# Attention pieces on a Trainium2 core: stacked rows written straight from SBUF to SBUF instead of by way of DRAM

## The chip, the cores and the metric

One NeuronCore of a Trainium2 chip runs the whole program. The metric is device time in microseconds (us) of one execution; the time before is the median of three runs. Engines are called PE (TensorE), DVE (VectorE), ACT (ScalarE), POOL (GpSimd) and SP (SyncE, which only issues transfers here).

## What is computed

The reference is a small audio tower: a patch tokenizer, two attention layers and two mixtures of experts over 16 sequences of 250 tokens with 256 features. The change lies in the first attention layer alone. It has 16 heads of 16 features, a causal mask and a bias that depends on the distance of two tokens:

```python
q = split_heads(x @ Wq + bq); k = split_heads(x @ Wk + bk); v = split_heads(x @ Wv + bv)
scores = jnp.einsum('bhid,bhjd->bhij', q, k)
rel = jnp.einsum('bhid,pd->bhip', q, rel_key)
rel_idx = jnp.clip(j - i + p - 1, 0, p - 1)
bias = jnp.take_along_axis(rel, ..., axis=3)
logits = jnp.where(causal, (scores + bias) * scale, -jnp.inf)
attn = jax.nn.softmax(logits, axis=-1)
out = jnp.einsum('bhij,bhjd->bhid', attn, v)
```

## The kernel before

The program is a row of stages with barriers between them: tokens, attention (`stage_attention`, lines 325 to 845), routed experts, linear attention, gated experts. Attention runs from about 107 to 683 us of the profiled span.

**Pieces.** q and k are needed in nearly float32 precision, but the products run in bf16. So POOL splits each (`split`, L493) into three bf16 pieces of falling size, `qp[0..2]` and `kp[0..2]`, each 128 partitions (16 features d times 8 head groups h) by 2 x 256 columns. One product of heads contracts over 96 rows at once: six slots of 16 features. The slot tables `Q_SLOTS, K_SLOTS = (0, 1, 0, 1, 2, 0), (1, 1, 0, 0, 0, 2)` say which piece of q meets which piece of k. These 96-row operands are `qs` and `ks` (three copies each, `FRONTS`), and the table of relative keys has the same form in `rels`. Features lie across partitions in the pieces, heads in the columns of the stacks, so data has to change partition: it goes through DRAM tensors `q_pieces` and `k_pieces`. `store(m)` (L452) writes six slots of q and six of k for sequence m, 12 transfers of 128 KB, and `restack(m)` (L460) waits for all 12 and loads two stacks of 768 KB.

**Relative bias.** For sequence s, PE multiplies q by `rels` (`rel_in`, L738), ACT and DVE copy the result to `ts[0]` and `ts[1]` (first 128 queries, the rest). `spill(s, tile)` (L465) stores it to the DRAM tensor `rel_t` (1 MB for tile 0, 2 MB for tile 1), `shift(s, tile)` (L472) loads it back with each row moved by one step (1 MB, 2 MB), into `bias0` (one copy) and `bias1` (two). `largest` on DVE (L565) adds it to the scores and takes the maximum; it waits for `b_loaded[0]` ahead of unit 0 and for `b_loaded[1]` ahead of unit 4 of each sequence.

**Order.** A sequence is 12 units of PE work: four of four heads, eight of two. During units 1 to 6 of sequence n the relative products of n+1 are made, at unit 9 and 10 the projections of q and k of n+3. All transfers of the stage stand in one hand-written order on SP's queue (L478 to L489):

```python
for n in range(-1, B - 1):
    if n + 2 < B: store(n + 2)
    spill(n + 1, 0)
    if n + 2 < B: restack(n + 2)
    shift(n + 1, 0)
    spill(n + 1, 1)
    shift(n + 1, 1)
```

In the text `spill0`, `shift0`, `spill1`, `shift1` are those calls for tile 0 and 1, and a round is one pass of this loop.

Of the kernel before, what the change touches and what calls it, by code (L numbers as in the profile page):

```python
# [19 lines left out]
BF16 = mybir.dt.bfloat16  # L20
# [5 lines left out]
B, S, D = 16, 250, 256  # L26
# [298 lines left out]
def stage_attention(nc, io, H, mv, rstd, ident):  # L325

    with Stage(nc, "at") as st:
# [6 lines left out]
        rels = sb("rels", [PIECE_ROWS, RELC], BF16)  # L334
# [6 lines left out]
        qd = nc.dram_tensor("q_pieces", (6, HD, HEADS, QP), BF16).ap()  # L341
        kd = nc.dram_tensor("k_pieces", (6, HD, HEADS, QP), BF16).ap()
# [6 lines left out]
        q_split, k_split, stored, stacked = sem("q_split"), sem("k_split"), sem("stored"), sem("stacked")  # L349
# [20 lines left out]
        def preclear():  # L370
            pool = nc.gpsimd
            pool.memset(bias1[0][:, :, 0:P - 1, :], -MASKED).then_inc(cleared, 1)
            for i in range(FRONTS):
                pool.memset(v1[i][:, :, :], 0.0).then_inc(cleared, 1)
            for t in qp + kp:
                pool.memset(t[:, :, S:QP], 0.0).then_inc(cleared, 1)
            pool.wait_ge(cleared, 10)
            for i in range(FRONTS):
                pool.memset(v1[i][:, :, 0:HEADS * VC].rearrange("p t (h c) -> p t h c", c=VC)[:, :, :, HD:VC], 1.0).then_inc(cleared, 1)
            pool.wait_ge(w_loaded, 16 * 4)  # L380
            split_high(pool, wh[:, :, :, :], w[:, :, :, :]).then_inc(w_split, 1)
            pool.wait_ge(w_split, 1)
            split_low(pool, wl[:, :, :, :], w[:, :, :, :], wh[:, :, :, :]).then_inc(w_split, 1)
            pool.wait_ge(rel_loaded, 16)
            pool.tensor_copy(relh[:, :], rel[:, :]).then_inc(consts, 1)
            pool.wait_ge(consts, 1)
            pool.tensor_tensor(rest[:, :], rel[:, :], relh[:, :], ALU.subtract).then_inc(consts, 1)
            pool.wait_ge(consts, 2)
            pool.tensor_copy(relm[:, :], rest[:, :]).then_inc(consts, 1)
            pool.wait_ge(consts, 3)  # L390
            pool.tensor_tensor(rel2[:, :], rest[:, :], relm[:, :], ALU.subtract).then_inc(consts, 1)
            pool.wait_ge(consts, 4)
            pool.tensor_copy(rels[0:2 * HD, :], relm[0:2 * HD, :]).then_inc(consts, 1)
            pool.wait_ge(consts, 5)
            pool.tensor_copy(rels[4 * HD:6 * HD, :], rel2[4 * HD:6 * HD, :]).then_inc(consts, 1)
            pool.wait_ge(consts, 6)
            pool.tensor_copy(rels[2 * HD:4 * HD, :], relh[2 * HD:4 * HD, :]).then_inc(consts, 1)
            pool.wait_ge(consts, 7)
            pool.tensor_copy(rels[4 * HD:5 * HD, :], relh[4 * HD:5 * HD, :]).then_inc(consts, 1)

        with Stage(nc, "aw") as weights:
            w = weights.sb("w", [P, DK, 4, D])
            rel, rest, rel2 = (weights.sb(n, [PIECE_ROWS, RELC]) for n in ("rel", "rest", "rel2"))
            relh, relm = (weights.sb(n, [PIECE_ROWS, RELC], BF16) for n in ("relh", "relm"))
            stage_tokens(nc, io, H, mv, preload, preclear)
# [42 lines left out]
        with nc.Block() as block:  # L448

            @block.sync  # L450
            def _(sp):
                def store(m):  # L452
                    for pieces, dram, slots, done in ((qp, qd, Q_SLOTS, q_split), (kp, kd, K_SLOTS, k_split)):
                        sp.wait_ge(done, 4 * (m + 1))
                        since(sp, stacked, 16 * 2 * m)
                        for i, piece in enumerate(slots):
                            sp.dma_start(dram[i].rearrange("d (h g) x -> (d h) (g x)", g=G), pieces[piece][:, :, :].rearrange("p g x -> p (g x)")).then_inc(stored, 16)

                def restack(m):
                    sp.wait_ge(stored, 16 * 12 * (m + 1))  # L460
                    since(sp, scored, (m - FRONTS + 1) * UNITS)
                    for stack, dram in ((qs, qd), (ks, kd)):
                        sp.dma_start(stack[m % FRONTS].rearrange("p h x -> p (h x)"), dram.rearrange("i d h x -> (i d) (h x)")).then_inc(stacked, 16)
# [14 lines left out]
                store(0)  # L478
                restack(0)
                sp.wait_ge(padded, 16 * 2)  # L480
                for n in range(-1, B - 1):
                    if n + 2 < B:
                        store(n + 2)
                    spill(n + 1, 0)
                    if n + 2 < B:
                        restack(n + 2)
                    shift(n + 1, 0)
                    spill(n + 1, 1)
                    shift(n + 1, 1)  # L489

            @block.gpsimd
            def _(pool):
                def split(m, lin, pieces, made, done):  # L493

                    pool.wait_ge(made, G * (m + 1))
                    since(pool, stored, 16 * 12 * m)
# [199 lines left out]
            def _(pe):  # L696
# [38 lines left out]
                def rel_in(s, j):  # L735

                    tile, hs = heads(j)
                    if j == 0:  # L738
                        pe.wait_ge(stacked, 16 * 2 * (s + 1))
# [80 lines left out]
                pe.wait_ge(consts, 8)  # L820
# [1131 lines left out]
def layout(i):  # L1952
# [18 lines left out]
    io["at_rel"] = np.tile(a["L0_attn_rel_key"][RELC:2 * RELC].T, (6, 1))  # L1971
# [33 lines left out]
```

## Time and profile before

| | before |
|---|---|
| median of 3 runs | 3213.19 us (3210.93 to 3215.33) |
| the profiled execution, own time | 3207.36 us |
| its span | 3205.5 us |
| mean granted TensorE clock | 0.964 of full |
| PE busy | 2978.2 us, 93% of the span |
| DVE / ACT / POOL busy | 62% / 34% / 11% |
| DRAM read / written | 143.08 MB / 115.23 MB |

The page cuts the span into 40 slices of 80 us; attention is slices 2 to 9. SP's row shows only the time in which a transfer is issued, not how long it takes; "us to landing" is from issue until its semaphore is full. A transfer waits in the rings of the 16 DMA engines behind those issued before it.

### The profile page before, as it was taken

Reading aid. Unit: us, or ns where it says so; the run is one execution under the profiler, and the core shown is the slowest. Engines: PE = TensorE matmul, PEld = TensorE weight load, DVE = VectorE, ACT = ScalarE, POOL = GpSimd, SP = SyncE. Lnnn points to the kernel's source line nnn. Section 1 sums busy time; section 2 is a strip of 40 time slices with the busy share of each in tenths; the row PEclk is TensorE's granted clock in tenths of the full one; section 3 lists DMA queues with packets and bytes.
Section 4 is the critical chain, followed back from the end, with each engine's and each line's share of the span. In section 5 each row is a group of like instructions: output and inputs, shape, how many; then the busy total and the mean of one; then the engine's idle time right before and its main releaser. Section 6 shows DMA issues by size and latency. Waiting matters only on the chain. (4 is left out here: it accounts for less than half of the span.)

```text
span 3205.5 us, 53453 instructions
## 1 busy us (share of the span) xinstructions
PE 2978.2 (93%) x17968; PEld 2601.4 (81%) x17968; DVE 1991.4 (62%) x4781; ACT 1104.7 (34%) x1987; POOL 352.8 (11%) x350
## 2 busy tenths in 40 slices
PE   8689889869999949999996999999999999999998
PEld 7588888768888848888884788888888888888887
DVE  6456556555454437777767667676666667666665
ACT  1176767652222214343432223222222222222222
POOL 2222222100000022222211001010100001010100
PEclk9799999989999979999998999999999999999999
DMA  1499999930000046566651000000000000000000
GB/s 55 125 287 284 278 290 279 280 118 1 1 1 0 1 114 143 144 151 146 148 118 66 0 0 26 0 26 0 26 0 13 13 0 26 0 26 0 0 25 26
DMA packets 141727, 259.79 MB, mean 81 GB/s; under 512 B 8607, under 2 KB 101740, under 8 KB 136846
## 3 DMA queue, kind: packets, MB, share of 16 engines
q1 hardware_dynamic: 141614, 258.34, 28.7%
q8 instruction: 64, 1.05, 0.1%
q14 instruction: 49, 0.40, 0.0%
HBM read 143.08 MB, written 115.23 MB: 81 GB/s over the span
## 5 line engine op out<-in xcount | busy, mean ns | idle before, releaser
L1930 PE MATMUL gm_down<-gm_w,gm_hh 128*125 128x512 f32 x2048 | 722.3, 395 | 5.4 <-DVE gm_hl L68 5.4
L1892 ACT ACTIVATE gm_hid<-gm_up,gm_b 128x500 f32<-128x500 f32 x512 | 347.1, 678 | 990.9 <-PE gm_up L1921 937.7
L1931 PE MATMUL gm_down<-gm_w,gm_hl 128*125 128x256 f32 x2048 | 576.1, 281 | 0.0
L1930 PEld LDWEIGHTS gm_down<-gm_w,gm_hh 128*125 128x125 f32 x2048 | 379.8, 185 | 102.8 <-DVE gm_hl L68 9.9
L1921 PE MATMUL gm_up<-gm_xh,gm_w1h 128*128 x1024 | 403.8, 394 | 13.0 <-ACT gm_hid L1892 11.3
L1921 PE MATMUL gm_up<-gm_xl,gm_w1h 128*128 x1024 | 401.9, 392 | 0.0
L1921 PE MATMUL gm_up<-gm_xh,gm_w1l 128*128 x1024 | 400.1, 391 | 0.0
L1931 PEld LDWEIGHTS gm_down<-gm_w,gm_hl 128*125 128x125 f32 x2048 | 381.5, 186 | 2.9
L68 DVE TENSOR_TENSOR gm_hl<-gm_hid,gm_hh 128x500 fp32r<-128x500 f32 x512 | 347.8, 679 | 17.5
L1870 DVE SCALAR_TENSOR_TENSOR H<-gm_down,gm_gate,H 125x256 f32 x256 | 122.2, 481 | 374.4 <-PE gm_down L1931 374.4
L64 DVE CAST gm_hh<-gm_hid 128x500 fp32r<-128x500 f32 x512 | 242.3, 473 | 101.1 <-ACT gm_hid L1892 93.6
L1446 ACT ACTIVATE fe_phi<-fe_phi_ps 128x500 f32<-128x500 f32 x256 | 149.7, 585 | 294.1 <-PE fe_phi_ps L1500 294.1
L1921 PEld LDWEIGHTS gm_up<-gm_xh,gm_w1h 128*128 128x128 f32 x1024 | 194.3, 190 | 57.3 <-ACT gm_hid L1892 15.4
L1921 PEld LDWEIGHTS gm_up<-gm_xh,gm_w1l 128*128 128x128 f32 x1024 | 194.6, 190 | 41.2
L575 DVE CUSTOM_DVE_ANT_0 at_prob<-at_score,at_bias 128x250 f32<-128x250 f32 (+1 forms) x512 | 154.9, 350 | 111.8 <-DMA at_bias<-rel_t 58.9
L1921 PEld LDWEIGHTS gm_up<-gm_xl,gm_w1h 128*128 128x128 f32 x1024 | 194.3, 190 | 36.0
L1348 DVE TENSOR_TENSOR fe_att<-fe_att_ps,fe_causal 125x375 f32<-125x375 f32 x256 | 135.7, 530 | 129.7 <-PE fe_att_ps L1507 129.1
L666 ACT ACTIVATE at_prob<-at_prob,at_nmax 128x250 f32<-128x250 f32 (+1 forms) x512 | 195.8, 448 | 51.9 <-DVE at_nmax L575 51.9
L68 POOL TENSOR_TENSOR gm_w1l<-gm_raw,gm_w1h 128x2048 fp32r<-128x2048 f32 x8 | 36.7, 4591 | 1189.7 <-ACT gm_w1h L1899 1189.6
L1097 ACT ACTIVATE rt_hid<-rt_up,rt_b 128x500 f32<-128x500 f32 x128 | 86.8, 678 | 213.3 <-PE rt_up L1118 213.3
L1517 PE MATMUL fe_av_ps<-fe_att,fe_vone 125*128 125x250 f32 x512 | 154.9, 384 | 0.9 <-DVE fe_att L1348 0.7
L1500 PE MATMUL fe_phi_ps<-fe_stk,fe_wst 80*128 80x500 f32 x256 | 118.6, 464 | 39.3 <-DMA fe_stk<-z_pieces 39.3
(280 smaller groups left out, 6076.2 us busy)
## 6 DMA issues: line engine op xcount, KB each, us to landing
rel_t<-at_ts SPq DMA_DIRECT2D x16, 2048.0 KB, 14.7
fe_stk<-z_pieces SPq DMA_DIRECT2D x16, 2048.0 KB, 16.1
at_bias<-rel_t SPq DMA_DIRECT2D x16, 2000.0 KB, 8.4
rel_t<-at_ts SPq DMA_DIRECT2D x16, 1024.0 KB, 9.9
at_bias<-rel_t SPq DMA_DIRECT2D x16, 1024.0 KB, 9.2
gm_raw<-in_gm_w SPq DMA_DIRECT2D x16, 1024.0 KB, 5.0
q_pieces<-at_qp SPq DMA_DIRECT2D x96, 128.0 KB, 7.2
k_pieces<-at_kp SPq DMA_DIRECT2D x96, 128.0 KB, 6.2
```

The costliest lines, as they stand in the source:

```text
L64: return eng.tensor_copy(high, x)
L68: return eng.tensor_tensor(low, x, high.bitcast(F32), ALU.subtract)
L575: v.tensor_tensor_reduce(out=prob[U % 3][:, cols], in0=score[U % 2][:, cols], in1=bias, scale=1.0, scalar=3.0e38, op0=ALU.add, op1=ALU.min ...
L666: last = nc.scalar.activation(p, p, ACT.Exp, bias=nmax[:, U % 3, i:i + 1], scale=-1.0)
L1348: nc.vector.tensor_tensor(att[h % 2][0:ROWS, :], att_ps[h % 2][0:ROWS, 0:S + ROWS], causal[0:ROWS, :], ALU.mult).then_inc(masked, 1)
L1446: nc.scalar.activation(phi[h % 2][:, :, :], phi_ps[h % 2][:, 0:2 * S].rearrange("p (c t) -> p c t", c=2), ACT.Exp).then_inc(exped, 1)
L1517: nc.tensor.matmul(av_ps[qt % 2][:, 0:S], vone[s][0:ROWS, 0, qt, head], att[h % 2][0:ROWS, 0:S], start=(hl == 0), stop=False)
L1870: nc.vector.scalar_tensor_tensor(row, down[t][0:ROWS, D:2 * D], g, row, ALU.mult, ALU.add).then_inc(low_added, 1)
L1892: nc.scalar.activation(hid[f % 2][:, :], up[f % 4][:, 0:CHUNK], ACT.Relu, bias=b1[:, ds(e, 1), f:f + 1].rearrange("p a f -> p (a f)")).the ...
L1921: last = nc.tensor.matmul(up[f % 4][:, 0:CHUNK], w[:, kk, cols], x[:, kk, tok], start=(i == 0), stop=(i == len(terms) - 1))
L1930: nc.tensor.matmul(down[t][0:ROWS, :], hh[:, f, rows], w2[:, f, :, :].rearrange("p a d -> p (a d)"), start=(f == 0), stop=False)
L1931: last = nc.tensor.matmul(down[t][0:ROWS, 0:D], hl[:, f, rows], w2h[:, f, :], start=False, stop=(f == FT - 1))
```

## The change

The DRAM tensors, the semaphore `stored`, `store` and `restack` go. `stack(m)` takes their place: 12 transfers of 128 KB, each from a piece (128 partitions) to 16 partitions of `qs` or `ks` that are six apart (`i:PIECE_ROWS:slots`), so that row 6d+i holds feature d of slot i. Both operands of each product have their 96 rows in the new order. `rels` is made the same way: POOL splits 16 rows once, and six transfers of 8 KB place them. `stack(m)` stands where `store` stood, ahead of `spill0`, and has `restack`'s wait on `scored` ahead of its first transfer; POOL's `split` waits for `stacked` instead of `stored`.

```diff
--- before.py
+++ after.py
@@ -331,22 +331,20 @@
         wh, wl = sb("wh", [P, DK, 4, D], R32), sb("wl", [P, DK, 4, D], R32)
         bq, bk = sb("bq", [P, G]), sb("bk", [P, G])
         bv, bo = sb("bv", [P, D]), sb("bo", [P, D])
-        rels = sb("rels", [PIECE_ROWS, RELC], BF16)
+        rels, relp = sb("rels", [PIECE_ROWS, RELC], BF16), [sb(f"relp{i}", [HD, RELC], BF16) for i in range(3)]
         bias0 = sb("bias0", [P, HP2, P, 2])
         bias1 = [sb(f"bias1{i}", [P, HP2, S, 2]) for i in range(2)]
         v1 = [sb(f"v1{i}", [P, 2, V1W]) for i in range(FRONTS)]
         qp = [sb(f"qp{i}", [P, G, QP], BF16) for i in range(3)]
         kp = [sb(f"kp{i}", [P, G, QP], BF16) for i in range(3)]
         skews = [Skew(nc, f"rel_t{t}", P * (t + 1)) for t in range(2)]
-        qd = nc.dram_tensor("q_pieces", (6, HD, HEADS, QP), BF16).ap()
-        kd = nc.dram_tensor("k_pieces", (6, HD, HEADS, QP), BF16).ap()
 
         loaded, w_loaded, w_split, cleared, padded, consts = (sem(n) for n in ("loaded", "w_loaded", "w_split", "cleared", "padded", "consts"))
         rel_loaded, h_biased = sem("rel_loaded"), sem("h_biased")
         xn_done, xt_mm, xt_evac, x_low = sem("xn_done"), sem("xt_mm"), sem("xt_evac"), sem("x_low")
         q_mm, k_mm, v_mm = sem("q_mm"), sem("k_mm"), sem("v_mm")
         q_lin, k_lin, v_evac = sem("q_lin"), sem("k_lin"), sem("v_evac")
-        q_split, k_split, stored, stacked = sem("q_split"), sem("k_split"), sem("stored"), sem("stacked")
+        q_split, k_split, stacked, rel_stacked = sem("q_split"), sem("k_split"), sem("stacked"), sem("rel_stacked")
         t_mm, t_act, t_dve = sem("t_mm"), sem("t_act"), sem("t_dve")
         t_stored, b_loaded = [sem(f"t{t}_stored") for t in range(2)], [sem(f"b{t}_loaded") for t in range(2)]
         scored, maxed, exped = sem("scored"), sem("maxed"), sem("exped")
@@ -382,26 +380,17 @@
             pool.wait_ge(w_split, 1)
             split_low(pool, wl[:, :, :, :], w[:, :, :, :], wh[:, :, :, :]).then_inc(w_split, 1)
             pool.wait_ge(rel_loaded, 16)
-            pool.tensor_copy(relh[:, :], rel[:, :]).then_inc(consts, 1)
+            pool.tensor_copy(relp[0][:, :], rel[:, :]).then_inc(consts, 1)
             pool.wait_ge(consts, 1)
-            pool.tensor_tensor(rest[:, :], rel[:, :], relh[:, :], ALU.subtract).then_inc(consts, 1)
+            pool.tensor_tensor(rest[:, :], rel[:, :], relp[0][:, :], ALU.subtract).then_inc(consts, 1)
             pool.wait_ge(consts, 2)
-            pool.tensor_copy(relm[:, :], rest[:, :]).then_inc(consts, 1)
+            pool.tensor_copy(relp[1][:, :], rest[:, :]).then_inc(consts, 1)
             pool.wait_ge(consts, 3)
-            pool.tensor_tensor(rel2[:, :], rest[:, :], relm[:, :], ALU.subtract).then_inc(consts, 1)
-            pool.wait_ge(consts, 4)
-            pool.tensor_copy(rels[0:2 * HD, :], relm[0:2 * HD, :]).then_inc(consts, 1)
-            pool.wait_ge(consts, 5)
-            pool.tensor_copy(rels[4 * HD:6 * HD, :], rel2[4 * HD:6 * HD, :]).then_inc(consts, 1)
-            pool.wait_ge(consts, 6)
-            pool.tensor_copy(rels[2 * HD:4 * HD, :], relh[2 * HD:4 * HD, :]).then_inc(consts, 1)
-            pool.wait_ge(consts, 7)
-            pool.tensor_copy(rels[4 * HD:5 * HD, :], relh[4 * HD:5 * HD, :]).then_inc(consts, 1)
+            pool.tensor_tensor(relp[2][:, :], rest[:, :], relp[1][:, :], ALU.subtract).then_inc(consts, 1)
 
         with Stage(nc, "aw") as weights:
             w = weights.sb("w", [P, DK, 4, D])
-            rel, rest, rel2 = (weights.sb(n, [PIECE_ROWS, RELC]) for n in ("rel", "rest", "rel2"))
-            relh, relm = (weights.sb(n, [PIECE_ROWS, RELC], BF16) for n in ("relh", "relm"))
+            rel, rest = (weights.sb(n, [HD, RELC]) for n in ("rel", "rest"))
             stage_tokens(nc, io, H, mv, preload, preclear)
         stage_rstd(nc, "r0", mv, rstd)
         xn, xh, xl = sb("xn", [P, 2, D]), sb("xh", [P, DK, S], R32), sb("xl", [P, DK, S], R32)
@@ -449,18 +438,16 @@
 
             @block.sync
             def _(sp):
-                def store(m):
-                    for pieces, dram, slots, done in ((qp, qd, Q_SLOTS, q_split), (kp, kd, K_SLOTS, k_split)):
+                slots = len(Q_SLOTS)
+
+                def stack(m):
+
+                    since(sp, scored, (m - FRONTS + 1) * UNITS)
+                    for dst, pieces, order, done in ((qs, qp, Q_SLOTS, q_split), (ks, kp, K_SLOTS, k_split)):
                         sp.wait_ge(done, 4 * (m + 1))
-                        since(sp, stacked, 16 * 2 * m)
-                        for i, piece in enumerate(slots):
-                            sp.dma_start(dram[i].rearrange("d (h g) x -> (d h) (g x)", g=G), pieces[piece][:, :, :].rearrange("p g x -> p (g x)")).then_inc(stored, 16)
-
-                def restack(m):
-                    sp.wait_ge(stored, 16 * 12 * (m + 1))
-                    since(sp, scored, (m - FRONTS + 1) * UNITS)
-                    for stack, dram in ((qs, qd), (ks, kd)):
-                        sp.dma_start(stack[m % FRONTS].rearrange("p h x -> p (h x)"), dram.rearrange("i d h x -> (i d) (h x)")).then_inc(stacked, 16)
+                        for i, piece in enumerate(order):
+                            sp.dma_start(dst[m % FRONTS][i:PIECE_ROWS:slots, :, :].rearrange("d (h g) x -> d h (g x)", g=G),
+                                         pieces[piece][:, :, :].rearrange("p g x -> p (g x)")).then_inc(stacked, 16)
 
                 def spill(s, tile):
                     done = 6 * s + (2 if tile == 0 else 6)
@@ -475,15 +462,16 @@
                     since(sp, maxed, (s - 1) * 2 * HEADS + HEADS if tile == 0 else (s - 1) * 2 * HEADS)
                     sp.dma_start(dst.rearrange("p a j h -> p a (j h)"), skews[tile].shifted(keys)).then_inc(b_loaded[tile], 16)
 
-                store(0)
-                restack(0)
+                sp.wait_ge(consts, 4)
+                for i, piece in enumerate(K_SLOTS):
+                    sp.dma_start(rels[i:PIECE_ROWS:slots, :], relp[piece][:, :]).then_inc(rel_stacked, 16)
+                stack(0)
                 sp.wait_ge(padded, 16 * 2)
                 for n in range(-1, B - 1):
                     if n + 2 < B:
-                        store(n + 2)
+                        since(sp, stacked, 16 * 2 * slots * (n + 2))
+                        stack(n + 2)
                     spill(n + 1, 0)
-                    if n + 2 < B:
-                        restack(n + 2)
                     shift(n + 1, 0)
                     spill(n + 1, 1)
                     shift(n + 1, 1)
@@ -493,7 +481,7 @@
                 def split(m, lin, pieces, made, done):
 
                     pool.wait_ge(made, G * (m + 1))
-                    since(pool, stored, 16 * 12 * m)
+                    since(pool, stacked, 16 * 12 * m)
                     parts = [t[:, :, 0:S] for t in pieces]
                     nc.gpsimd.tensor_copy(parts[0], lin[:, :, :]).then_inc(done, 1)
                     pool.wait_ge(done, 4 * m + 1)
@@ -736,7 +724,7 @@
 
                     tile, hs = heads(j)
                     if j == 0:
-                        pe.wait_ge(stacked, 16 * 2 * (s + 1))
+                        pe.wait_ge(stacked, 16 * 12 * (s + 1))
                     if j % 2:
                         pe.wait_ge(t_act, 6 * s + (j + 1) // 2)
                     else:
@@ -817,7 +805,7 @@
                     q_in(m)
                     k_in(m)
                     v_in(m)
-                pe.wait_ge(consts, 8)
+                pe.wait_ge(rel_stacked, 16 * 6)
                 for j in range(UNITS):
                     rel_in(0, j)
                 xt_in(2)
@@ -1968,7 +1956,7 @@
         io[f"at_b{k}"] = by_row(a[f"L0_attn_b{k}"]).reshape(G, P).T
     for k in "vo":
         io[f"at_b{k}"] = a[f"L0_attn_b{k}"][None]
-    io["at_rel"] = np.tile(a["L0_attn_rel_key"][RELC:2 * RELC].T, (6, 1))
+    io["at_rel"] = a["L0_attn_rel_key"][RELC:2 * RELC].T
     io["rt_wr"], io["rt_br"] = a["L0_ffn_router_w"].T, a["L0_ffn_router_b"][None]
     io["rt_ids"] = np.arange(E0, dtype=np.float32)[None]
     io["rt_own"] = np.repeat(np.eye(E0, dtype=np.float32), H0, 1)
```

**A round of SP's queue.** The rows are SP's instructions for one pass of the loop (the round that makes the bias of the third sequence and the stacks of the fourth). `at_` is the attention stage's prefix, 128x512 is partitions by elements. Before:

```order
L457 DMA q_pieces<-at_qp 128x512 [waits at_stacked,at_q_split]
L457 DMA q_pieces<-at_qp 128x512 x5
L457 DMA k_pieces<-at_kp 128x512 [waits at_stacked,at_k_split]
L457 DMA k_pieces<-at_kp 128x512 x5
L470 DMA rel_t<-at_ts 1024x1x256 [waits at_b0_loaded,at_t_dve,at_t_act]
L463 DMA at_qs<-q_pieces 96x4096 [waits at_scored,at_stored]
L463 DMA at_ks<-k_pieces 96x4096
L476 DMA at_bias<-rel_t 128x8x256 [waits at_maxed,at_t0_stored]
L470 DMA rel_t<-at_ts 1024x1x512 [waits at_b1_loaded,at_t_dve,at_t_act]
L476 DMA at_bias<-rel_t 128x8x500 [waits at_maxed,at_t1_stored]
```

And of the change:

```order
L449 DMA at_qs<-at_qp 16x8x512 [waits at_q_split,at_scored,at_stacked]
L449 DMA at_qs<-at_qp 16x8x512 x5
L449 DMA at_ks<-at_kp 16x8x512 [waits at_k_split]
L449 DMA at_ks<-at_kp 16x8x512 x5
L457 DMA rel_t<-at_ts 1024x1x256 [waits at_b0_loaded,at_t_dve,at_t_act]
L463 DMA at_bias<-rel_t 128x8x256 [waits at_maxed,at_t0_stored]
L457 DMA rel_t<-at_ts 1024x1x512 [waits at_b1_loaded,at_t_dve,at_t_act]
L463 DMA at_bias<-rel_t 128x8x500 [waits at_maxed,at_t1_stored]
```

The two stack loads between `spill0` and `shift0` are gone, the 12 transfers ahead of `spill0` now end in the stacks, and the wait on `at_scored` has moved ahead of them.

**SP's queue at the start of the stage.** Before:

```order
L457 DMA q_pieces<-at_qp 128x512 [waits at_q_split]
L457 DMA q_pieces<-at_qp 128x512 x5
L457 DMA k_pieces<-at_kp 128x512 [waits at_k_split]
L457 DMA k_pieces<-at_kp 128x512 x5
L463 DMA at_qs<-q_pieces 96x4096 [waits at_stored]
L463 DMA at_ks<-k_pieces 96x4096
```

And of the change:

```order
L467 DMA at_rels<-at_relp 16x256 [waits at_consts]
L467 DMA at_rels<-at_relp 16x256 x5
L449 DMA at_qs<-at_qp 16x8x512 [waits at_q_split]
L449 DMA at_qs<-at_qp 16x8x512 x5
L449 DMA at_ks<-at_kp 16x8x512 [waits at_k_split]
L449 DMA at_ks<-at_kp 16x8x512 x5
```

Six small transfers for `rels` stand ahead of the first stacks, and the first relative product no longer has a second round trip behind the 12 transfers.

## Rows read from the trace of the kernel before

**Rows 1.** The page, part 2: busy tenths of the DMA engines in 40 slices of 80 us

```profile
DMA  1499999930000046566651000000000000000000
```

**Rows 2.** Windows: the 14 rounds from first to last `shift1`; busy us (count), clock, DMA share, GB/s

```profile
162.65:626.10 463.45, 420.08 (x3680) 393.03 (x3681) 275.71 (x1242) 323.64 (x777) 108.55 (x121) 0.96 0.95 285
```

**Rows 3.** Timeline of SP, one round: start us, us of issuing, line, transfer

```profile
294.29 0.38 SPq L476 DMA_DIRECT2D at_bias<-rel_t  x1
294.77 3.33 SPq L457 DMA_DIRECT2D q_pieces<-at_qp  x6
...
301.81 0.71 SPq L470 DMA_DIRECT2D rel_t<-at_ts  x1
306.75 0.32 SPq L463 DMA_DIRECT2D at_qs<-q_pieces  x1
...
312.45 0.38 SPq L476 DMA_DIRECT2D at_bias<-rel_t  x1
312.93 0.54 SPq L470 DMA_DIRECT2D rel_t<-at_ts  x1
327.26 0.38 SPq L476 DMA_DIRECT2D at_bias<-rel_t  x1
```

**Rows 4.** Timeline of SP: the first round, then the end, without stores and stack loads

```profile
162.65 0.38 SPq L476 DMA_DIRECT2D at_bias<-rel_t  x1
...
179.79 0.39 SPq L476 DMA_DIRECT2D at_bias<-rel_t  x1
...
195.84 0.38 SPq L476 DMA_DIRECT2D at_bias<-rel_t  x1
...
626.10 0.38 SPq L476 DMA_DIRECT2D at_bias<-rel_t  x1
...
637.91 0.36 SPq L476 DMA_DIRECT2D at_bias<-rel_t  x1
641.87 0.52 SPq L470 DMA_DIRECT2D rel_t<-at_ts  x1
650.09 0.36 SPq L476 DMA_DIRECT2D at_bias<-rel_t  x1
```

**Rows 5.** Waits from 100 to 720 us, of SP, DVE, PE: total, times, longest

```profile
SPq L476 <- DMA rel_t<-at_ts: 282.8, 32, 15.0
DVE at_prob L575 <- DMA at_bias<-rel_t: 58.9, 23, 6.3
PE at_rel_ps L746 <- DVE at_ts L446: 41.0, 18, 5.3
```

**Rows 6.** Timeline at the start of the stage: SP, POOL, PE

```profile
118.95 2.80 SPq L457 DMA_DIRECT2D q_pieces<-at_qp  x6
...
127.93 0.32 SPq L463 DMA_DIRECT2D at_qs<-q_pieces  x1
...
134.26 1.09 POOL L504 TENSOR_TENSOR at_kp<-at_resid,at_kp 128x500 bf16<-128x500 f32 x1
...
135.94 0.58 PE L746 MATMUL at_rel_ps<-at_rels,at_qs 96*128 96x128 bf16 x4 [7.91 <-DMA at_ks<-k_pieces]
```

**Rows 7.** Timeline of DVE: unit 0 of sequence 0 and of sequence 1

```profile
159.14 0.29 DVE L575 CUSTOM_DVE_ANT_0 at_prob<-at_score,at_bias 128x128 f32<-128x128 f32 x1 [1.68 <-PE at_score L755]
...
190.25 0.29 DVE L575 CUSTOM_DVE_ANT_0 at_prob<-at_score,at_bias 128x128 f32<-128x128 f32 x1 [1.71 <-DMA at_bias<-rel_t]
```

**Rows 8.** Timeline of POOL and DVE around the `shift1` issued at 327.26 us

```profile
324.66 1.10 POOL L504 TENSOR_TENSOR at_kp<-at_resid,at_kp 128x500 bf16<-128x500 f32 x1
...
335.82 0.42 DVE L575 CUSTOM_DVE_ANT_0 at_prob<-at_score,at_bias 128x250 f32<-128x250 f32 x1 [4.00 <-DMA at_bias<-rel_t]
```

**Rows 9.** The tile `q_pieces`: least, median and most from issue to landing

```profile
DMA to landing us min/median/max: 1.7/7.3/9.5
```

**Rows 10.** The page, part 6: linear attention's load to 16 adjacent partitions, KB, us to landing

```profile
fe_stk<-z_pieces SPq DMA_DIRECT2D x16, 512.0 KB, 7.0
```

**Rows 11.** Timeline of SP in linear attention: two transfers with a three-dimensional pattern

```profile
1222.94 3.21 SPq L1225 DMA_DIRECT2D z_pieces<-fe_sqh  x2
```

## The prediction

> **What bounds the kernel now.** I read the busy tenths of the page first. The DMA engines are at 9 of 10 in slices 2 to 7, which are attention, and nowhere else for long [rows 1]. The change touches attention only, so the rest of the program keeps its time, and the question is what sets the pace of this stage. The windows view over the 14 middle rounds gives 463.45 us, 33.1 us each, with the DMA engines 95% busy and PE busy 420.08 us of it, 30.0 us a round, at a granted clock of 0.96 [rows 2]. Both are near full, so the next view is SP's timeline [rows 3]. Follow one round from `shift1` at 294.29 to `shift1` at 327.26: the 12 stores go out at once, `spill0` right behind them, then SP waits for the stores (306.75), for `spill0` to land (312.45), and for `spill1` to land (327.26). No wait in it is for an engine. The waits say the same: SP stood 282.8 us for `rel_t` stores to land, DVE 58.9 us for `at_bias`, and PE 41.0 us for a DVE copy, which comes late when DVE stands for its bias [rows 5]. So the stage is a closed loop of transfers: a round lasts as long as its transfers take in the rings plus the landings SP waits for, and the engines follow at 33.1 us though PE needs about 30.
>
> **The loop in two stretches.** From `shift1` to `shift0` a round takes 17.14 us (162.65 to 179.79) [rows 4] or 18.16 us (294.29 to 312.45) [rows 3]; I use 17.7. From `shift0` to the next `shift1` it takes 16.05 us [rows 4] or 14.81 us [rows 3]; I use 15.4. Together 33.1, as measured. The last rounds have neither stores nor stack loads and so show the loop without them [rows 4]. `shift1` at 626.10 to `shift0` at 637.91 is 11.8 us: the 2 MB of `shift1`, the 1 MB of `spill0`, the landing. `spill1` at 641.87 to `shift1` at 650.09 is 8.2 us: 2 MB and the landing. The difference, 3.6 us, is what 1 MB adds, so `shift0` and `spill1` together take 8.2 + 3.6 = 11.8 us. The loop without pieces is 23.6 us, and the pieces cost 33.1 - 23.6 = 9.5 us a round: the stores 17.7 - 11.8 = 5.9, the stack loads 15.4 - 11.8 = 3.6 (part of their transfer ran while SP waited for `spill0` anyway).
>
> **Removed: the stack loads.** 32 transfers of 768 KB go, and with them the wait for the stores. Their 3.6 us a round go from the path in full. What they covered is counted: the landing of `spill0` now has nothing behind it in the rings, and the 11.8 us of the last rounds contain that bare landing.
>
> **Changed: the 12 transfers now end in SBUF.** They keep their number, 128 KB each, their place behind `shift1` and their source. No row of this trace shows a write from SBUF to SBUF, nor one to 16 partitions that are six apart. From below: as stores they cost 5.9 us, and a write to SBUF could be faster than one to DRAM, so a gain isn't excluded; I come to it as a rival. From above, within what is alike: the two stack loads write the same 1.5 MB to the same 96 partitions, and the first pair, alone in the rings, takes 8.0 us from 127.93 until PE starts on it at 135.94 [rows 6]. Less the 1.7 us that the quickest piece needs from issue to landing [rows 9], that is 6.3 us. I take 6.5, near this, since both ends of the transfer are now partitions. A round is then 23.6 + 6.5 = 30.1 us. The far upper bound is the load to 16 adjacent partitions in linear attention, 512 KB in 7.0 us [rows 10]: less 1.7 that is 5.3, three times over 15.9 us.
>
> The Trainium skill (SBUF — State Buffer, Door 1: The DMA port swizzle) says that a transfer is only as fast as the number of 16 ports its partitions reach, and that bits 2 to 4 and 6 of the partition number pick the port. By it 16 adjacent partitions reach four ports, and 16 that are six apart reach 13 or 14; the 96 rows load the busiest port with eight, and by the page's 27.2 GB/s a port the stack would be an estimated 4.8 us. The slow load of [rows 10], about 100 GB/s, agrees with four ports. By this rule the round would be 28.4 us instead of 30.1, if nothing else held it.
>
> **Issuing.** SP needs 3.33 us for six stores [rows 3], 12 in about 7 us, and the rings still work on `shift1` meanwhile. The new transfers have a three-dimensional destination. The only row like it needs 3.21 us for two [rows 11]; 12 at 1.6 us would be 19 us, and `spill0` would go out late. But those two stand behind full rings, so I take 0.6 us each, hidden, and keep the other for the range.
>
> **The floor of the engines.** PE is busy 30.0 us a round. At a granted clock of 0.96 some 0.04 x 33.1 = 1.3 us of that is lost to the 1.2 GHz level, and part comes back once DVE's stalls go. Sequence 0 shows a round with no bias wait before it ends: 159.14 to 190.25, less the 1.71 of waiting, 29.4 us [rows 7]. I take 29.5 us as the floor. The loop at 30.1 lies barely above it, and where two bounds are this near each sometimes makes the other wait, for which I add 0.3 us: 30.4 us a round. What is late next is thus still the bias, by a little, with PE right behind.
>
> **Moved: the wait for the old stack.** `stack` needs the scores of sequence n-1 and both splits ahead of `spill0`; before, the first came after it. Behind that wait stand `spill0`, `shift0` and all the rest, and DVE waits for those. Today the split of k ends at 325.8, ahead of `shift1` at 327.26, and the k transfers are issued some 4 us later still; DVE, meanwhile, waits for this `shift1` in unit 4, until 335.82, so the last sequence's scores are long done [rows 8]. Price: nothing. POOL's wait for `stacked` is for a stack issued most of a round earlier: nothing.
>
> **The start.** The first relative product waits 7.91 us for the stack load at 135.94; PE has nothing else [rows 6]. The first 12 transfers go out from 118.95 on, and the load after them waits until 127.93 for their landing. In the change PE can start there. This saves 7.9 us, if sequence 0's bias keeps up: the second stack waits for POOL until 135.4 [rows 6], `spill0` goes out at about 138.4, some 3 us after the split, and its landing and `shift0` just make unit 0 at about 151 (159.14 less 7.9). `rels` by six small transfers and fewer POOL operations lie in the token stage or ahead of 118.95: nothing. The end of the stage is work of the engines: nothing.
>
> **The sum.** 14 rounds x (33.1 - 30.4) = 37.8 us, and 7.9 at the start: 45.7 us less. The profiled execution took 3207.4 us (span 3205.5), 5.8 us under the median of 3213.2, so the median becomes **3167.5, say 3168 us**. With the stack at 5.9 us the floor holds, 29.8 with the 0.3: 54 us less, 3159. With it at 8.0 the round is 31.6: 29 us less, 3184.
>
> **Rivals.**
> *The engines take over, with the clock back.* The stack needs 5 us or less, the loop 28.6 or less, and PE, never starved, gets back its 1.3 us: 30.0 - 1.3, plus 0.5 of short waits, 29.2 us a round. 14 x 3.9 + 7.9 = 62.5 less: 3151 us. For it: the floor is near, and no DRAM write is left in the pieces. The page's port rule (the Trainium skill, as above) leads here. Against it: a stack load is no faster than 6.3 us today.
> *The write to 16 partitions is slow: slower.* If each of the 12 transfers is held to the rate of [rows 10], the stack takes 15.9 us and a round 39.5. 14 x 6.4 = 90 us more, less 7.9 at the start: 3295 us. It decides from 9.5 us for the stack on (with the start's gain, from 10.1), about 1.5 times today's packets. For it: each transfer aims at a few partitions, as that load does, and [rows 11] would act at the same place. Against it: the stack loads reach the same 96 rows, at 6.3 us.
> *The gain is eaten.* At 8 to 10 us for the stack, from contention of reads and writes in SBUF, the time lies between 3184 and 3213 us, no change at its end.
>
> **How the numbers follow.** Forecast 58%, engines take over 18%, gain eaten 10%, slow write 14%. What a measurement of this kernel tells from no change is about 0.2%, 6.4 us. Of the eaten gain a third falls within it. Faster 0.82, same 0.04, slower 0.14. The range goes from just under the fast rival, 3147, to the middle of the third, 3200; it leaves out the slow one and half of the eaten one.
>
> **What would show it.** SP's timeline: `shift1` every 30.4 us; `shift1` to `shift0` about 18.3 and on to `shift1` 12.1. If the first stretch is over 21, the stack is slow; if both shrink and SP waits for POOL or PE, the engines rule. DVE's wait for `at_bias` falls from 58.9 to under 20 us. DRAM traffic falls by 25 MB each way. The first relative product starts near 128. The prediction is wrong if rounds stay at 33 us, or if the last shifts show a loop without pieces other than 23.6 us.

## The result and the profile after

The change makes the kernel faster, by half of what was forecast: a median of 3189.5 us (3187.4 to 3194.1, four runs) against 3214.3 for the kernel before in the same comparison, a ratio of 0.9929 with a 95% interval of 0.9917 to 0.9941. Forecast were 3168 us and a ratio of 0.986. The time lies inside the range of 3147 to 3200, in the part that belonged to the eaten gain.

The page of the kernel after, parts 1 to 3:

```profile
span 3185.6 us, 53395 instructions
...
DMA  2388888710000055656542000000000000000000
...
HBM read 117.84 MB, written 90.06 MB: 65 GB/s over the span
```

DRAM traffic is down by 25.2 MB each way, as the sum of the pieces says. In attention the DMA engines are at 8 tenths and no longer at 9 [rows 1]. The windows view of the 14 rounds from first to last `shift1`, in the columns of [rows 2]:

```profile
157.41:603.32 445.91, 410.40 (x3667) 383.69 (x3666) 274.82 (x1240) 320.36 (x770) 105.72 (x118) 0.98 0.86 247
```

A round takes 445.91 / 14 = 31.85 us, where 30.4 were forecast and 33.1 stood before. The DMA share fell to 0.86 (it goes above 1 where the rings are full, as the windows below show), so the rings now stand still for a seventh of the time or more. The loop is still the bound and not the engines, as e1 shows further down; the waits from 100 to 720 us, beside [rows 5], say who still waits.

```profile
SPq L463 <- DMA rel_t<-at_ts: 321.6, 32, 12.5
DVE at_prob L563 <- DMA at_bias<-rel_t: 45.8, 17, 6.5
PE at_rel_ps L734 <- DVE at_ts L435: 33.6, 19, 5.5
```

SP waits longer for the two spills than before (321.6 us, not 282.8), and DVE for the bias almost as long (45.8, not 58.9). SP's timeline of one round and the start of the next, beside [rows 3]:

```profile
284.15 0.36 SPq L463 DMA_DIRECT2D at_bias<-rel_t  x1
284.62 4.12 SPq L449 DMA_DIRECT2D at_qs<-at_qp  x6
288.79 4.70 SPq L449 DMA_DIRECT2D at_ks<-at_kp  x6
293.59 0.55 SPq L457 DMA_DIRECT2D rel_t<-at_ts  x1
303.59 0.37 SPq L463 DMA_DIRECT2D at_bias<-rel_t  x1
304.06 0.55 SPq L457 DMA_DIRECT2D rel_t<-at_ts  x1
316.16 0.37 SPq L463 DMA_DIRECT2D at_bias<-rel_t  x1
```

`spill0` goes out at 293.59 and SP then has nothing to do for 10 us, until it has landed. Over the 14 rounds the stretch from `shift1` to `shift0` is 19.2 us (18.6 to 20.1) and the one from `shift0` to `shift1` 12.6 us (11.7 to 13.6). The last round without a stack still shows 11.9 us for the first stretch, so the stack costs 7.3 us. Windows of the same round, columns as before: three microseconds in which the stack moves, then four around the issue of `shift0` at 303.59.

```profile
292.65:295.65 3.00, 3.00 (x30) 2.92 (x29) 2.17 (x10) 3.00 (x7) 0.00 (x0) 1.00 1.14 225
...
302.50:303.50 1.00, 1.00 (x12) 1.00 (x10) 0.75 (x2) 0.40 (x1) 0.00 (x0) 1.00 0.04 5
303.50:304.50 1.00, 1.00 (x11) 0.99 (x10) 0.87 (x6) 0.24 (x2) 0.00 (x0) 1.00 0.00 0
304.50:305.50 1.00, 1.00 (x11) 1.00 (x10) 1.00 (x5) 1.00 (x3) 0.00 (x0) 1.00 0.74 82
305.50:306.50 1.00, 1.00 (x11) 1.00 (x11) 0.92 (x5) 1.00 (x4) 0.00 (x0) 1.00 0.84 253
```

The last column, GB/s, holds the two findings. The stack moves at 225 GB/s. The same window of the kernel before, 8.5 us behind a `shift1`, with the stores in it:

```profile
302.79:305.79 3.00, 3.00 (x28) 2.65 (x27) 2.04 (x10) 2.81 (x8) 0.00 (x0) 1.00 1.09 380
```

So a piece of the same size and packets moves at 380 GB/s to DRAM and at 225 to the 16 rows. And around 303.59 two microseconds pass with 5 and 0 GB/s, then one with 82: `spill0` has been written, its semaphore has not arrived, and nothing else is queued. PE was busy throughout those windows; the gap shows later, as DVE's wait for the bias.

### The profile page after: what moved, and what is told of

Its sections match the earlier page's. It is cut to its first block and busy times, and to the rows that moved or that the text cites. A ratio compares the mean times of both kernels' runs of the same rounds, so it can differ in the third digit from the quotient of the medians.

```text
span 3185.6 us, 53395 instructions
## 1 busy us (share of the span) xinstructions
PE 2973.1 (93%) x17968; PEld 2593.4 (81%) x17968; DVE 1992.3 (63%) x4781; ACT 1105.0 (35%) x1987; POOL 351.7 (11%) x346
## 6 DMA issues: line engine op xcount, KB each, us to landing
rel_t<-at_ts SPq DMA_DIRECT2D x16, 2048.0 KB, 11.9
```

## The experiments

I take two questions: what holds the round at 31.85 us, and why the stack takes 7.3 us. `shift1` to `shift1` is the round, averaged over the same 14 rounds in every kernel. e1, e2, e5, e6 and e7 leave old or other data in the stacks, so for them the round, which lies in attention alone, says more than the whole time. Each ratio is taken to the kernel before in the same comparison. Where "one run" stands there is a single execution; the four of the change lie 7 us apart, which is 0.5 us a round, so a smaller difference of rounds proves nothing by itself. The rate is the mean GB/s of twelve windows, in rounds 3 to 14, each from 8.5 to 11.5 us behind `shift1`, where only pieces move.

| kernel | time, us | ratio to before (95%) | round, us | rate, GB/s |
|---|---|---|---|---|
| before | 3214.3 | | 33.10 | 379 |
| the change | 3189.5 | 0.9929 (0.9917 to 0.9941) | 31.85 | 224 |
| e1 no pieces | 3156.5 | 0.9830 (0.9812 to 0.9848) | 29.48 | |
| e2 stores only | 3157.0 | 0.9828 (0.9813 to 0.9843) | 29.58 | 379 (rounds 3 to 6) |
| e3 adjacent rows | 3252.2 | 1.0114 (1.0096 to 1.0131) | 35.76 | 152 |
| e4 stack second | 3152.8 | 0.9812 (0.9799 to 0.9825) | 29.55 | |
| e5 read from DRAM | 3184.6, one run | | 31.04 | 248 |
| e6 written to padded DRAM | 3158.6, one run | | 29.48 | 379 (rounds 3 to 6) |
| e7 straight rows | 3181.5, one run | | 30.95 | 270 |
| e8 stack split | 3155.2 | 0.9823 (0.9805 to 0.9841) | 29.55 | |
| e9 seven apart | 3195.2, one run | | 31.43 | 241 |
| e10 eight apart | 3211.2, one run | | 32.30 | 209 |
| e11 before, k's load moved | 3165.5 | 0.9848 (0.9824 to 0.9872) | 30.33 | |

In e2 and e6 the rate holds for the rounds in which SP still issues early enough. Later SP waits for POOL's split first, and the window shows how fast it issues (200 to 280 GB/s), not how fast the rings move.

### The floor: no pieces, and stores only

```diff
+                        if m >= FRONTS:
+                            sp.sem_inc(stacked, 16 * slots)
+                            continue
```

> The stacks of sequences 3 to 15 are left out: no transfer of pieces after the third sequence, the stacks keep the first three sequences' data. What the engines need is then all that is left. Theory A (transfers still set the pace of the changed kernel, 31.85 us a round): the loop of the remaining transfers is about 24.5 us (11.9 from shift1 to shift0 as in the last round, 12.6 on to the next shift1), below what PE needs, so rounds fall to the engines' floor of 29 to 29.5 us, about 33 us under the changed kernel. Rival (the engines already set the pace and the transfers only seem to): rounds stay within 0.5 us of 31.85 and the time within 7 us.

```diff
+                            if m >= FRONTS:
+                                dram = qd if dst is qs else kd
+                                sp.dma_start(dram[i], pieces[piece][:, :, :].rearrange("p g x -> p (g x)")).then_inc(stacked, 16)
+                                continue
```

> For sequences 3 to 15 the 12 transfers go to DRAM, as whole 128-row stores, as before the change, and nothing loads them back (the stacks keep old data). Theory A (a piece written from SBUF to SBUF costs more in the loop than one stored to DRAM): shift1 to shift0 falls from 19.2 us to the 17.7 of before, rounds are 30.3 us or the engines' floor if that is above, some 20 us under the changed kernel in all. Rival (the target makes no difference, the first stretch grew because the stack loads no longer overlap): the first stretch stays at 19.2 and the time within 7 us of the changed kernel.

Without pieces the round is 29.48 us and the kernel 33 us under the changed one. Theory A holds and the floor of the engines is measured: 29.5 us, as taken from [rows 7]. The waits of e1 on DVE for the bias, and on SP for POOL, from 150 to 620 us:

```profile
DVE at_prob L566 <- DMA at_bias<-rel_t: 11.4, 4, 5.3
```

```profile
SPq L447 <- POOL at_qp L495: 60.4, 12, 5.5
```

SP now waits for an engine; the loop runs ahead and the engines set the pace. Stores alone come to the same floor (29.58), so 12 transfers to DRAM in that place, with nothing to load them back, would have cost nothing, while 12 into SBUF cost 2.3 us a round. The first stretch of 17.7 us can't be checked here, since the floor hides it: it measured 17.3. The rival, that the target doesn't matter, falls. The landing of `spill0` is as bare in e2 as in the change, as this window ahead of the `shift0` of 296.31 shows:

```profile
296.09:297.09 1.00, 0.81 (x8) 0.56 (x5) 0.77 (x3) 0.15 (x1) 0.00 (x0) 1.00 0.00 0
```

So the bare landing doesn't hold the round above the floor by itself. It does so together with the slow stack.

### The place of the stack: the landing of the first spill

```diff
-                    if n + 2 < B:
-                        since(sp, stacked, 16 * 2 * slots * (n + 2))
-                        stack(n + 2)
                     spill(n + 1, 0)
+                    if n + 2 < B:
+                        since(sp, stacked, 16 * 2 * slots * (n + 2))
+                        stack(n + 2)
                     shift(n + 1, 0)
```

> stack(n+2) is issued behind spill0 instead of ahead of it, where the stack loads stood before. Theory A (the loop loses time while spill0 lands with empty rings): SP waits for spill0's landing while the stack is being moved, shift0 starts without a gap, a round loses 2 to 3 us and comes to the engines' floor, 29.5 us, total 25 to 33 us under the changed kernel. Rival (rings are full anyway, bytes set the pace, 86% busy or not): rounds stay near 31.8 and the time within 7 us.

Nothing but the order on SP's queue changes, and the whole loss above the floor goes: 3152.8 us, a round of 29.55, at the floor of e1. SP's timeline of e4, one round:

```profile
302.39 0.37 SPq L463 DMA_DIRECT2D at_bias<-rel_t  x1
308.66 0.55 SPq L457 DMA_DIRECT2D rel_t<-at_ts  x1
309.31 5.53 SPq L449 DMA_DIRECT2D at_qs<-at_qp  x6
314.89 4.37 SPq L449 DMA_DIRECT2D at_ks<-at_kp  x6
319.35 0.54 SPq L463 DMA_DIRECT2D at_bias<-rel_t  x1
320.00 0.64 SPq L457 DMA_DIRECT2D rel_t<-at_ts  x1
331.82 0.37 SPq L463 DMA_DIRECT2D at_bias<-rel_t  x1
```

`shift0` goes out at 319.35, the moment the last k transfer is issued: `spill0` has landed behind the stack's issue, and SP doesn't stand. Here `spill0` even waits for the engines (302.39 to 308.66). The stack is as many transfers into the same rows, only now it costs nothing. The windows view of e4's 14 rounds:

```profile
156.01:569.76 413.75, 400.51 (x3637) 377.06 (x3638) 273.49 (x1230) 317.31 (x762) 107.39 (x119) 0.99 0.87 266
```

The clock is 0.99, and PE is busy 400.51 / 14 = 28.6 us a round where it was 30.0 before [rows 2]. By the prediction's way of counting, a rise from 0.96 to 0.99 gives back an estimated 1.0 of the 1.3 us that it put down to the lower clock; the rest of the fall is about what the 43 matmuls would take by which these rows are fewer (3637, not 3680).

```diff
+                    spill(n + 1, 0)
                     if n + 2 < B:
                         since(sp, stacked, 16 * 2 * slots * (n + 2))
-                        stack(n + 2)
-                    spill(n + 1, 0)
+                        stack(n + 2, (0,))
                     shift(n + 1, 0)
                     spill(n + 1, 1)
+                    if n + 2 < B:
+                        stack(n + 2, (1,))
                     shift(n + 1, 1)
```

> The six transfers for q stand behind spill0, the six for k behind spill1, so that both landings that SP waits for are covered. If transfers still held e4 back in some rounds, it is 3 to 10 us under e4 (3152.8), rounds under 29.5. If e4 is at the engines' floor, as its rounds of 29.55 beside the 29.48 without pieces say, the time is within 4 us of e4.

e8, with both landings covered, is at 3155.2 and 29.55 us, no better than e4. In its 14 rounds SP waits for spills for 2.4 us in all, where in those of e4 it is 173.5, and the round stays the same: nothing is left above the floor.

### The same cover in the kernel before

```diff
                     if n + 2 < B:
-                        restack(n + 2)
+                        restack(n + 2, (0,))
                     shift(n + 1, 0)
                     spill(n + 1, 1)
+                    if n + 2 < B:
+                        restack(n + 2, (1,))
                     shift(n + 1, 1)
```

> The kernel before, by way of DRAM, with the stack load of k moved behind spill1, so that it runs while spill1 lands; q's load stays behind spill0. Both landings are covered, no byte is saved. Theory A (a landing with empty rings costs about 2 us of a round, the rest is bytes): rounds go from 33.1 to about 31, 25 to 30 us less in all, about what the change itself gained. Rival (9 MB a round are the limit of the rings, gap or no gap): rounds stay within 0.5 us of 33.1.

This saves no byte and takes the round from 33.10 to 30.33 us, 0.7 us under what was expected, and the time to 3165.5, 47 us less than before where 25 to 30 were expected. The edit covers the landing of `spill1` and also takes k's load out of the way of `shift0`; how the 2.8 us divide between the two no run says. The profiled execution is the slowest of its four (3175.1, the others 3159 to 3170), so the round is that of a slower one. It beats the change under study. The windows view of e11's 14 rounds:

```profile
159.62:584.24 424.62, 403.89 (x3634) 380.38 (x3634) 273.16 (x1222) 319.24 (x767) 110.04 (x123) 0.98 1.00 312
```

The DMA share is 1.00 and the rate 312 GB/s, not 285 [rows 2]; in windows of 1 us over the round from 312.14 to 342.11 the least is 108 GB/s. So 9 MB a round were not the limit at 33.1; the round had one open landing, `spill1`'s. What remains above the floor here, 0.8 us a round, is as much as PE's wait for the load of k that was moved back, 11.6 / 14 = 0.8 us (waits of e11 from 160 to 584 us):

```profile
PE at_rel_ps L748 <- DMA at_ks<-k_pieces: 11.6, 5, 4.9
```

### The rate of the stack: which rows are written

```diff
-dst[m % FRONTS][i:PIECE_ROWS:slots, :, :]
+dst[m % FRONTS][i * HD:(i + 1) * HD, :, :]
```

> Each of the 12 transfers of a stack, and the six of rels, writes 16 adjacent partitions instead of 16 that are six apart. Packets, bytes and number are the same. Theory A (rate set by how many groups of partitions a transfer reaches): as slow as linear attention's load to 16 adjacent partitions, the stack takes 14 to 17 us instead of 7.4, shift1 to shift0 about 26 to 29 us, rounds 38 to 41 us, 90 to 130 us over the changed kernel. Theory B (an SBUF-to-SBUF packet of 1 KB takes its 80 ns whatever rows it goes to): no difference beyond 7 us.

The six transfers of `rels` are edited alike. The direction is theory A's, the size is not: the first stretch is 22.9 us and the stack 11.0, not 14 to 17. One window of e3, while the stack moves:

```profile
316.64:319.64 3.00, 0.21 (x2) 0.00 (x0) 1.25 (x5) 0.78 (x2) 0.00 (x0) 1.00 1.14 142
```

The rings hold several of these transfers at once, each for another 16 rows, and linear attention's load of [rows 10] has only one group of rows to write. That they overlap is my reading, no run isolates it. Theory B (80 ns a packet whatever the rows) is refuted.

```diff
-PIECE_ROWS = 6 * HD
+STEP = 7
+PIECE_ROWS = STEP * (HD - 1) + 6
...
-dst[m % FRONTS][i:PIECE_ROWS:slots, :, :]
+dst[m % FRONTS][i:PIECE_ROWS:STEP, :, :]
```

> Rows 7d+i instead of 6d+i for feature d of slot i, in stacks of 111 rows whose unused rows are zero (cleared by DVE at the start of the stage, which delays it by some us). The 16 rows of a transfer now fall in 14 or 15 different groups (by bits 2 to 4 and 6 of the row), not 13 or 14. Theory P (the number of groups reached sets the rate): the windows in which the stack moves show 225 to 250 GB/s and rounds fall by 0 to 0.7 us. Rival Q (any spread does the same): within 10 GB/s of the 224 of six apart.

> Rows 8d+i, stacks of 126 rows, otherwise as e9. The 16 rows of a transfer fall in 8 groups only. Theory P: between the 152 GB/s of 16 adjacent rows (4 groups) and the 224 of six apart (13 or 14 groups), at 170 to 205, stack 8 to 9.5 us instead of 7.3, rounds 32.5 to 34 us. Rival Q (rows need only be spread): 224 within 10, rounds 31.9.

e10 is e9 with `STEP = 8`. The diff above doesn't show that DVE clears the stacks at the start, since rows of them stay unused. The rates order as theory P has it: 152 GB/s for 4 groups of rows, 209 for 8, 224 for 13 or 14, 241 for 14 or 15, and the rounds with them: 35.76, 32.30, 31.85, 31.43 us. e10's rate lies 4 GB/s above the expected span and its round 0.2 us under it; the rival Q falls, since it allowed 10 GB/s around 224 and the two rates lie 15 and 17 away. The step from 31.85 to 31.43 us alone would be too small for one execution each. The times of e9 and e10 contain the clearing of the stacks: their first `shift1` is at 170 us and not at 157, so the rounds are what to compare. (e3's is at 169 and e5's at 164.)

The Trainium skill (SBUF — State Buffer, Door 1: The DMA port swizzle) gives the groups: bits 2 to 4 and 6 of the row pick one of 16 ports. The order of the four rates agrees with it. The sizes don't: by an estimate from its 27.2 GB/s a port, 13 ports would make 354 GB/s, where 224 were measured, and four would make 109, where 152 were, with several transfers in flight.

### The rate of the stack: source, target, or both in SBUF

```diff
+                            if m >= FRONTS:
+                                dram = qd if dst is qs else kd
+                                sp.dma_start(dst[m % FRONTS][i:PIECE_ROWS:slots, :, :].rearrange("d (h g) x -> d h (g x)", g=G), dram[i]).then_inc(stacked, 16)
```

> For sequences 3 to 15 the 12 transfers read a DRAM copy of sequence 0's pieces instead of the pieces in SBUF, and write the same rows six apart (the data is that of sequence 0). Only the source changes. Theory T (the rows written hold the stack at 225 GB/s): the windows of 1 us in which only the stack moves still show 210 to 240 GB/s. Theory S (the source, 16 engines reading groups of 8 adjacent partitions each, holds it): they rise to 300 or more. Theory R (SBUF on both sides is what costs): they rise as well, which e6 and e7 tell from S.

```diff
+        qd = nc.dram_tensor("q_pieces", (6, HD, GH + 1, G * QP), BF16).ap()
...
+                                sp.dma_start(dram[i, :, 0:GH, :], pieces[piece][:, :, :].rearrange("p g x -> p (g x)")).then_inc(stacked, 16)
```

> For sequences 3 to 15 the 12 transfers write a DRAM tensor whose 16 groups of 8 rows are padded, so that the transfer keeps the 16x8x512 pattern and the way it is dealt out to the engines, but no SBUF row is written (stacks keep old data). Only the target changes. Theory T (rows written): the rate rises from 225 towards the 381 GB/s of plain stores. Theory S (the way the source is read under this pattern): it stays at 210 to 240 GB/s. Theory R (both sides SBUF): it rises to about 380.

```diff
+                            for i in range(GH):
+                                sp.dma_start(flat[:, i * G * QP:(i + 1) * G * QP],
+                                             pieces[i % 3][0:PIECE_ROWS, :, :].rearrange("p g x -> p (g x)")).then_inc(stacked, 16)
```

> For sequences 3 to 15 a stack is filled by 16 transfers of 96 rows, each row copied to the same partition of the stack (the data is not that of the stack), 1 KB packets, same bytes, SBUF to SBUF. Theory R (both sides SBUF costs): the rate stays near 225 GB/s. Theories T and S (how rows meet the engines): each engine now works on six neighbouring rows on both sides, the rate is 260 GB/s or more, as in the 96-row stack loads of before (246 to 260).

The windows of e5, e6 and e7 behind the `shift1` of 318.60, 306.56 and 311.53, one kernel each:

```profile
327.10:330.10 3.00, 3.00 (x29) 2.92 (x28) 2.12 (x9) 2.87 (x7) 0.00 (x0) 1.00 1.06 257
```

```profile
315.06:318.06 3.00, 2.84 (x25) 2.33 (x23) 2.77 (x15) 2.74 (x8) 0.00 (x0) 1.00 1.09 380
```

```profile
320.03:323.03 3.00, 2.96 (x27) 2.88 (x28) 2.23 (x8) 2.73 (x7) 0.00 (x0) 1.00 1.11 265
```

With the pieces as source, in the same 16x8x512 pattern, but DRAM as target, the rate is 380 GB/s (e6): theory S, the source alone, is refuted, and so is the pattern. With DRAM as source and the rows six apart as target it is 248 (e5), 8 above the span that theory T gave and far below the 300 of theory S. With SBUF on both sides and each row copied to the same row number it is 270 (e7), so SBUF to SBUF as such doesn't set 224 either. Most of the fall from 379 comes with writing the 96 rows; the other 24 GB/s, between e5 and the change, appear only when the source is in SBUF too. By which mechanism stays open. e5, e6 and e7 are one execution each; e5's twelve windows lie between 232 and 262 GB/s, the change's between 210 and 247.

## Why the prediction was right and wrong

**Right.** The bound was the loop on SP's queue and not the engines (e1, e2, e4). The first wait of PE and the wait for the old stack behaved as priced: the first relative product starts at 128.27 us, no row of the changed kernel shows SP waiting for `scored`, and in the 14 rounds none for POOL. The floor of 29.5 us was measured as worked out (e1, e4), and the clock's 1.3 us came back for the most part (e4). The slow rival needed 9.5 us for the stack; six apart it was 7.3, and its neighbour e3, with 11.0 us, is slower than the kernel before, as that rival had it.

**Wrong.** The kind of bound was right, but the gain came out at half, since three terms of the sum were mis-sized, all to the same side: the stack, the stretch of `shift0` and `spill1`, and the start. The round came out at 31.85 and not 30.4.

*The stack, taken at 6.5 us, costs 7.3.* The stretch from `shift1` to `shift0` is 19.2 and not 18.3: 0.9 x 14 = 13 us. I priced it by the first pair of stack loads, less a landing. e5 says that writing these rows from DRAM goes at 248 GB/s and the change's own route at 224, which is 1.57 MB / 224 GB/s = 7.0 us of moving. The other price that the prediction gave, an estimate of 4.8 us, was further off, and the upper end of 8.0 took the 7.3 in.

*`shift0` and `spill1`, taken at 11.8 us, take 12.6.* Less the 0.3 us added for the two bounds this is 0.5 x 14 = 7 us. In the same stretch the removed stack loads, credited with 3.6 us, gave 2.8 (15.4 to 12.6). That `shift0` starts in empty rings doesn't explain it: the 11.8 us are by their working the stretch from 626.10 to 637.91 [rows 4], whose `shift1` also starts in empty rings. The megabyte of that stretch is `spill0`'s, though, and it was taken as the price of `shift0`'s. Here are windows about 3 us behind an issue: in the change behind `shift1` (284.15) and behind `shift0` (303.59), and in the kernel before behind its last `shift0` (637.91), which has no spill right behind it.

```profile
287.15:288.15 1.00, 1.00 (x12) 0.97 (x12) 0.49 (x1) 1.00 (x5) 0.84 (x1) 1.00 1.03 402
```

```profile
306.50:307.50 1.00, 1.00 (x12) 0.99 (x11) 0.17 (x1) 0.40 (x2) 0.00 (x0) 1.00 1.04 265
```

```profile
640.90:641.90 1.00, 1.00 (x11) 1.00 (x10) 0.69 (x1) 0.98 (x3) 0.00 (x0) 1.00 1.09 387
```

In the loop `shift0`, with `spill1` 0.5 us behind it, moves at 265 GB/s; alone it moved at 387. Why stays open.

*The start gave 5.2 us (162.65 to 157.41) and not 7.9.* The relative products did start earlier by 7.7 us, and `spill1` went out 6.3 us earlier; the 1.4 us between them were spent behind `shift0`, which went out only at 145.39, with `spill1` right behind it at 145.91. And the two then shared the rings, while before `spill1` had 3 us of distance, so it took 11.5 us to `shift1` and not 10.4. Against the 7.9 this is 2.7 us.

Together 23 us of the 45.7. The last `shift1` before the end is 22.8 us earlier (626.10 to 603.32), which is the change of the stage; the medians moved by 24.8.

**What the prediction saw and did not follow.** It says that the landing of `spill0` has nothing behind it now, and the 11.8 us of the last rounds do contain it (11.9 in the change); but it took it as given. e4 shows what it cost: with the stack behind `spill0` the same bytes over the same route run at the floor, 2.3 us a round less. Whether it cost more than the slow write isn't shown: pieces that move at 379 GB/s and leave the landing bare also come to the floor (e2), and the floor hides what either would give beyond it. The 3.6 us credited for the removed stack loads were what those loads cost over a landing they covered. The forecast of DVE's wait for the bias, under 20 us, failed with it (45.8); in e4 it is 7.8.

```profile
DVE at_prob L563 <- DMA at_bias<-rel_t: 7.8, 3, 2.6
```

## What to carry to other kernels

Where one queue issues a closed chain of transfers, look in windows of a microsecond for stretches without bytes just ahead of an issue: each is a landing that could lie under a transfer that is needed anyway. Moving such a transfer gave 2.3 us a round here (e4) and 2.8 in the kernel before (e11), where saving a sixth of the bytes gave 1.25. A bare landing costs nothing where the engines set the pace (e2), and covering one more gives nothing there (e8). Before taking out a transfer, ask which wait it was covering. When a bound is read from "share busy", 95% can still hide the one gap that sets the pace.

## What the runs showed of the hardware

Transfers of 128 KB in 1 KB packets from 128 partitions, several in flight, move at 380 GB/s to DRAM (before, e2, e6), and at 152, 209, 224 and 241 GB/s into 16 SBUF rows that are adjacent, eight, six and seven apart (e3, e10, the change, e9). The pattern 16x8x512 takes SP longer to issue than the plain one: by the views of the tile `q_pieces`, of e2 and of e6, a median of 600 ns instead of 455, with DRAM as target in both. (The columns are least, median and most in ns, then first and last start.) Behind the last byte of a spill about two microseconds pass with hardly any bytes until the next load moves (5 and 0 GB/s around 303.59), and that load then needs one to two more to come to its rate (82, 253, 265 GB/s).

```profile
L453 SPq DMA_DIRECT2D q_pieces<-at_qp x78: 332/455/1626, 189.3 to 548.7; - x78
```

```profile
L453 SPq DMA_DIRECT2D q_pieces<-at_qp x78: 550/600/1629, 190.9 to 548.9; - x78
```

The prediction's 0.6 us a transfer was near: the change's own transfers have medians of 612 ns (q) and 652 ns (k) by the views of the tiles `at_qs` and `at_ks`, and `spill0`, issued 9.4 us behind `shift1`, still finds the stack moving (225 GB/s above), so the 12 stay hidden.
